# Layer 2 over the cells: the third bf16 part on VectorE, with GpSimd idle in the pass

### Which function is being tuned?

```python
src, dst = (edges[0], edges[1])
edge_feat = jnp.concatenate([vertices[src], vertices[dst]], axis=-1)
edge_feat = jnp.maximum(edge_feat @ ew1 + eb1, 0.0) @ ew2 + eb2
aggregated = jnp.zeros_like(vertices).at[dst].add(edge_feat)
combined = jnp.concatenate([vertices, aggregated], axis=-1)
return jnp.maximum(combined @ vw1 + vb1, 0.0) @ vw2 + vb2
```

### What does the change do?

GpSimd no longer takes part in the pass. `lo` runs on VectorE, last in its round, on the unit that `left` treats in the same round. The order of VectorE's round becomes `result`, `left`, `pick`, `mark`, `lo`; `left` and `mark` work two units behind `pick` instead of one, and `result` four instead of three. The lists of ScalarE, TensorE and SyncE stay.

```diff
@block.vector
-                over(dve, [(0, pick), (1, left), (1, mark), (3, result)], PER, UNITS, 1)
+                def lo(k, i):
+                    n, b, u, odd, s = unit(k, i)
+                    mid_ready.wait(dve, n + 1)
+                    nc.vector.tensor_tensor(part(s, 2), rem3(s), part(s, 1), ALU.subtract).then_inc(three_ready.sem, 1)
+
+                over(dve, [(4, result), (2, left), (0, pick), (2, mark), (2, lo)], PER, UNITS, 1)
...
@block.gpsimd
-                def lo(k, i):
-                    n, b, u, odd, s = unit(k, i)
-                    mid_ready.wait(pool, n + 1)
-                    nc.gpsimd.tensor_tensor(part(s, 2), rem3(s), part(s, 1), ALU.subtract).then_inc(three_ready.sem, 1)
-
-                over(pool, [(0, lo)], PER, UNITS, 1)
+                hold(pool)
```

### Where does the old version spend its time?

The page is one execution under the profiler, slowest core; times in us unless marked ns, Lnnn a source line. Parts: engine busy times, 40 slices in busy tenths (PEclk is TensorE's granted clock), DMA queues, the critical chain, the costliest instruction groups (busy, mean ns, idle before and its releaser), DMA issues. The chain is left out here.

```text
span 8438.2 us, 174484 instructions
## 1 busy us (share of the span) xinstructions
PE 5875.3 (70%) x43699; PEld 4994.5 (59%) x43699; DVE 5358.2 (64%) x12025; ACT 2604.6 (31%) x6191; POOL 5217.7 (62%) x5420
## 2 busy tenths in 40 slices
PE   5888888888655555555466666777787777777773
PEld 4777777777444444444344445666656666666661
DVE  4333333333555555555599968999947777777775
ACT  1111111111233333333355543443323333333330
POOL 3777777777477777777644422333327777777770
PEclk9999999999655555555555558999955555555555
DMA  3444444444222222222232313444423333233320
GB/s 95 125 121 124 121 125 121 125 121 124 53 67 67 67 67 67 67 67 67 66 108 104 110 57 124 167 163 163 147 65 82 83 83 82 82 82 83 82 73 8
DMA packets 633198, 802.45 MB, mean 95 GB/s; under 512 B 295416, under 2 KB 444270, under 8 KB 626678
## 3 DMA queue, kind: packets, MB, share of 16 engines
q1 hardware_dynamic: 431704, 458.26, 18.2%
q0 software_dynamic: 150432, 258.62, 10.9%
q10 hardware_dynamic: 50830, 82.24, 3.1%
HBM read 646.08 MB, written 153.20 MB: 95 GB/s over the span
## 5 line engine op out<-in xcount | busy, mean ns | idle before, releaser
L1135 POOL DMA_INDIRECT work<-p_tab,idx x3136 | 2972.8, 948 | 1226.4 <-issue 952.0
L1171 PE MATMUL bank<-rows,stack_all 64*128 64x128 f32 x6272 | 1622.7, 437 | 731.8 <-DVE stack_all L1304 731.2
L1171 PEld LDWEIGHTS bank<-rows,stack_all 64*128 64x128 f32 x6272 | 1393.8, 324 | 899.0 <-DVE stack_all L1304 601.7
L1586 POOL DMA_INDIRECT cells<-msg_all,idx_e x1564 | 1500.2, 959 | 547.7 <-issue 474.3
L1323 DVE TENSOR_TENSOR work<-work,bank 128x512 f32<-128x512 f32 x784 | 539.3, 688 | 1429.7 <-DMA work<-p_tab,idx 1419.6
L1601 PE MATMUL bank<-rows,stack_all 32*128 32x64 f32 x3136 | 767.1, 422 | 904.6 <-ACT stack_all L1624 904.6
L1601 PEld LDWEIGHTS bank<-rows,stack_all 32*128 32x128 f32 x3136 | 696.2, 323 | 986.0 <-ACT stack_all L1624 734.9
L1185 PE MATMUL bank<-onehot,msg_all 128*128 128x32 f32 (+1 forms) x6272 | 1176.3, 351 | 13.2 <-DVE onehot L1387 9.2
L1185 PEld LDWEIGHTS bank<-onehot,msg_all 128*128 128x128 f32 (+1 forms) x6272 | 1071.6, 277 | 188.6 <-issue 178.6
L1236 ACT ACTIVATE msg_all<-work 128x512 f32<-128x512 f32 x392 | 246.9, 630 | 1753.4 <-DVE work L1323 1749.1
L1945 POOL TENSOR_TENSOR msg_all<-work,msg_all 128x448 bf16<-128x448 f32 x343 | 354.8, 1034 | 667.3 <-ACT msg_all L1921 667.3
(11 more groups left out here) (221 smaller groups left out, 8741.5 us busy)
## 6 DMA issues: line engine op xcount, KB each, us to landing
work<-idx_t SPq DMA_DIRECT2D x343, 448.0 KB, 4.3
cells<-fill_row ACTq DMA_DIRECT2D x98, 796.2 KB
parts<-cells SPq DMA_DIRECT2D x49, 1592.5 KB, 6.6
stack_all<-dst_f SPq DMA_DIRECT2D x1176, 64.0 KB
work<-p_tab,idx POOLq DMA_INDIRECT x3136
stack_all<-in_feat_cols SPq DMA_DIRECT2D x784, 64.0 KB
work<-in_edge SPq DMA_DIRECT2D x392, 128.0 KB
cells<-msg_all,idx_e POOLq DMA_INDIRECT x1564
```

Of the source, the lines that this page charges most:

```text
L1135: pool.indirect_dma_start(z[q][:, j * hid:(j + 1) * hid], None, p_tab[layer], bass.IndirectOffsetOnAxis(ap=idx[q][:, j:j + 1], axis=0))\
L1171: mm = nc.tensor.matmul(bank[q % 2][:, j * hid:(j + 1) * hid], stack[q][0:depth, j * P:(j + 1) * P], rows[q][0:depth, 0:hid], start=True, ...
L1586: pool.indirect_dma_start(cells, bass.IndirectOffsetOnAxis(ap=idx_e[q][0:n, j:j + 1], axis=0), row_buf[q][0:n, j * ROW:(j + 1) * ROW], Non ...
```

### How fast was the old version?

| | before |
|---|---|
| time, median of 3 runs | 8430.17 us (8426.71 to 8432.96) |
| time of the profiled execution | 8439.92 us |
| its span in the profile | 8438.2 us |
| VectorE busy over the span | 5358.2 us (64%) |
| GpSimd busy over the span | 5217.7 us (62%) |
| VectorE busy in 5300 to 5700 us, inside the pass | 387.02 of 400 us |
| TensorE matmuls busy there | 291.94 us |
| GpSimd busy there | 145.88 us |
| ScalarE busy there | 161.81 us |
| granted TensorE clock there | 0.97 |

### What was predicted before the run?

The prediction took VectorE to bound the pass, going from one instruction to the next. It summed -21 us for the rounds, -11 for less waiting and about 2 for start and drain: 8430 - 30 = 8400 us, between 8370 and 8422.

### Faster or slower?

The edit hardly moved the run time (-0.25%).

| | before | after |
|---|---|---|
| time, median of 7 runs each | 8431.52 us (8426.71 to 8434.25) | 8408.68 us (8395.89 to 8418.29) |
| ratio after to before, 95% interval | | 0.9975 [0.9964, 0.9986] |
| span of the profiled execution | 8438.2 us | 8411.6 us |
| first to last start of `pick` | 5134.1 to 6096.5: 962.4 us | 5129.0 to 6068.1: 939.1 us |
| the usual distance from `pick` to `pick` | 2.74 us | 2.66 us |

The change made the kernel faster by 0.25%, 23 us. The pass, from first to last `pick`, became 23.3 us shorter (962.4 - 939.1), as much as the medians differ; the two profiled executions differ by 26.6 us, because in the second one the pass also began 5.1 us earlier and what follows the last `pick` took 1.8 us longer.

The account below looks back on a forecast made before the run.

Parts of the forecast that it names:

- `pick` to lose 0.60 us: In each round of the pass, `pick` takes 1.29 us beside GpSimd's work and 0.69 with GpSimd idle: 0.60 us less.
- `lo` to cost 0.62 on VectorE: In each round, `lo` added on VectorE was put at 0.62 us, 0.54 from start to start.
- strongest rival: `lo` on VectorE costs 1241 ns: round grows 0.56 us, about +190 us, to 8620 us; chance of slower 0.07.
- VectorE bounds the pass: In steady state VectorE goes from one instruction to the next; `pick`, `left` and `mark` sum to a 2.74 us round.
- Plain units: Rounds of the pass, net of `pick`'s loss and added `lo`: -0.06 us x 343 = -21 us.
- 0.03 us of waiting in every round: The second unit of distance gives `left` slack after ScalarE's first part, removing about 0.03 us per round: -11 us, an estimate.
- a longer start and end: The pass's longer start and drain were put at perhaps 2 us of added time.

### Why was the prediction right, and which step of it failed?

The main cause of the result: before the change, `pick` (VectorE's compare of 128 x 1792 bf16, which makes the one-hot matrices for the gather) ran into GpSimd's subtraction `lo` in nearly every unit of seven cells and was held up until that ended, 1.29 us instead of 0.68. With the subtraction on VectorE the meeting is gone, but VectorE does 0.62 us more. One wait was exchanged for work of nearly the same length: the unit fell from 2.74 to 2.66 us, and the kernel from 8431.5 to 8408.7 us. The forecast was 8400 us, between 8370 and 8422.

**The terms that held.** The forecast took `pick` to lose 0.60 us and `lo` to cost 0.62 on VectorE; measured were 1286 to 681 ns at the median, and 623 ns. The stand-ins were good: the two `pick`s at the start of the pass, where GpSimd was still idle, and a tile of the same size elsewhere in the kernel. The forecast's strongest rival, that `lo` would cost the 1241 ns of the subtraction in layer 1's pass (line 1763), did not come true, since that figure too was a VectorE instruction beside GpSimd's work: it takes 616 ns in its first unit, which ends before GpSimd begins, and 1280 at the median.

```profile
L1763 DVE TENSOR_TENSOR work<-parts,work x343: 616/1280/1310, 4204.3 to 4956.4; 128x448 f32<-128x448 f32 x172
```

The Trainium skill, page "SBUF — State Buffer", section "Who interferes with whom", tells of one pair of SBUF ports that VectorE and GpSimd share: a `tensor_scalar` can take it in a two-port mode, an instruction with two SBUF inputs contends with GpSimd's reads, and one with at most one SBUF input outside such modes does not. This case agrees in which instructions waited: `pick` is a `tensor_scalar`, the subtraction of layer 1 has two SBUF inputs, and both were held up; `left` (the f32 rest of the split) and `mark` (the second one-hot compare), one SBUF input and one PSUM input each, kept 0.62 and 1.08 us where GpSimd worked beside them, with the order alone changed. That the ports are the reason is not shown by a run here.

**The step that failed.** The forecast said that VectorE bounds the pass, going "from one instruction to the next", and added up its instructions; `result`, a reduction once in seven units, was reckoned to cost the same before and after. But the busy time of `pick` held 0.6 us of waiting, and the real bound before was a loop over three engines: `left` on VectorE, then ScalarE's second part, then GpSimd's subtraction, then the rest of `pick` and `left` again, 2.73 us. Work on VectorE that fits into the wait was free. An added reduction of 0.28 us in all 343 units of the kernel before left the time at 8448.1 us against 8447.0, and the pass at 961.9 us against 962.4. After the change VectorE really is the bound, and `result` costs its 0.27 us: 48 x 0.27 = 13 us that the forecast had not. The sum for a plain unit came out well all the same, because only the round after the change has to be the sum of VectorE's instructions for that; but with the wait taken for work, the forecast could not see that a change of order alone takes it away.

**The sum, once more.** From first to last `pick` there are 342 distances. Plain units: 342 x (2.735 - 2.66) = 26 us less, where 21 was forecast (2.735 is the mean of the distances of 2.73 and 2.74 that most units show). Stops at the turns of the loop, whose body holds 42 units, and at the start: about 27 us before (962.4 - 342 x 2.735) and 16 after (939.1 - 342 x 2.66 - 13), 11 less. That the forecast also had 11 us there is luck: it took them for 0.03 us of waiting in every round, which greater distance between `pick` and `left` would remove, but plain rounds had no idle time on VectorE, and greater distance without the move of the subtraction left VectorE's waits before `left` at 27.9 us against 28.0. `result`: 13 more. Together 24, against 23.3 measured in the pass and 22.8 between the medians. The forecast was 30 (21 and 11, less 2 for a longer start and end; from the last `pick` to the last `result` it is 1.2 us longer, and the start did not change). So the range was met with one term right by luck, one missing, and one too small.

**What lay beside it.** The two halves of the change do not add up. The move of the subtraction alone, in the old order, shortened the pass by 11 us. The order alone (`left`, `pick`, `mark`, with `pick` two units ahead), with the subtraction still on GpSimd, took 8256.6 us against 8447.0, ratio 0.9789 [0.9761, 0.9817]: there the subtraction falls beside `mark` and `left`, `pick` takes 0.68 us, and the unit 2.13 us. Given that order, putting the subtraction on VectorE costs 2.66 - 2.13 = 0.53 us per unit and wins back only part of it, about 12 us of shorter stops, since no wait on GpSimd is left in the plain units. That GpSimd's work and not something else stretches `pick` was shown by giving GpSimd a useless subtraction in the changed kernel: `pick` went from 0.68 to 1.14 us, the pass from 939.1 to 1075.4 us, and the kernel to 8565.7 us in its one run.

What stays open: why the engines stop at the turns of the loop, and why it takes both halves of the change together to shorten these stops.

### What carries over to other kernels?

A busy engine may be waiting inside an instruction: compare one instruction's shortest and usual durations, and see whether its end follows the end of something on another engine. If it does, look for the loop of waits that sets the round, before adding up the engine's work; a bit of work that varies (here `result`, once in seven units) tells the two apart, for in a loop the instruction that holds the wait shrinks by as much. And before work is moved off an engine that disturbs another, try to move it in time, to stand beside instructions that it doesn't disturb.

### What did the hardware show that was not expected?

- The part of `pick` after GpSimd's end was 0.48 to 0.49 us whether it had started 0.22, 0.38 or 0.51 us into GpSimd's work; alone it takes 0.68 us. Once, in the run with the order alone, it started 0.04 us before GpSimd's work, still waited for its end, and took 1.55 us. Either about 0.2 us of `pick` pass while it is held up, or the hold ends about 0.2 us before GpSimd's recorded end; no run tells the two apart.
- The wait can change sides, and one and the same code can settle either way. In the trace with the added reduction, layer 1's pass, whose code is that of the kernel before, took 706.7 us from first to last `left` (line 1763) instead of 752.1. Its `left` took 618 ns at the median instead of 1280: it starts 0.1 us ahead of GpSimd's subtraction, and then GpSimd takes 1.40 us instead of 1.03. That execution took 8404.96 us; of the 19 runs of the kernel before, two took 8404 to 8406 us and most about 8447, which the same flip would explain, but no trace here shows those two.

```profile
L1763 DVE TENSOR_TENSOR work<-parts,work x343: 610/618/1447, 4210.5 to 4917.2; 128x448 f32<-128x448 f32 x172
```

```profile
4603.59 0.62 DVE L1763 TENSOR_TENSOR work<-parts,work 128x448 f32<-128x448 f32 x1
...
4603.69 1.40 POOL L1814 TENSOR_TENSOR work<-work 128x448 bf16<-128x448 f32 x1 [0.56 <-ACT work L1790]
```

- At each turn of the loop over 42 units the pass loses some us that no work explains. Before the change `left` stood 3.6 to 4.7 us there, waiting for ScalarE, and with the order alone 3.9 to 4.9; with the whole change VectorE shows 1.6 to 2.4 us of "issue" and behind it up to 0.75 us of waiting for TensorE, once 1.80 us for ScalarE; with the move of `lo` alone 18.4 us of "issue" in six turns.
